# Normalising batch 0 in four pieces, and a later tanh for batch 1, in a transport and expert block on one core

## The chip, the core and the metric

The kernel runs on one core of one Trainium2 chip. The metric is the device time of one execution in microseconds (us). Three executions of the kernel before took 219.3, 219.49 and 220.21 us; the median is 219.49. All data is fp32.

## What is computed

`x` holds 2 batches of 128 channels and 1024 positions. Cut to what matters:

```
xn = layernorm over channels (x)
q, k, v = W xn + b                         # 128 channels each
C = q k^T / sqrt(128)                      # 1024 x 1024, per batch
u = logm - logsumexp(C, rows);  w = logm - logsumexp(C + u, columns)
x = x + exp(C + u + w) v
t = tokens of x;  g = layernorm(t) Wg + bg
top 2 of 8 experts, softmax over the two
t = t + sum over the two: weight * (gelu(layernorm(t) W1[e] + b1[e]) W2[e] + b2[e])
```

The products take two passes each on TensorE, so the trace counts two MATMUL for one.

## The kernel before, in words

The program is written by hand: for each engine one list of instructions, in the order in which that engine runs them, and semaphores between them. There is no planner, so the order in a list is the order of the work, and a wait holds everything behind it in the same list.

**Start.** SP loads `x` in four halves of 512 columns (L304). For batch 0, halves u = 0 and 1, `norm_mean` (L461) multiplies by a matrix of 1/128 into a PSUM bank of `ps_a`, `centre` (L901, VectorE) subtracts, `norm_square` (L745, ScalarE) squares, `norm_var` (L468, TensorE) sums the squares in the same bank, `norm_seed` (L752, ScalarE) takes Ln (L756), Exp (L760) and Square (L762) as a first guess, and `norm` (L907, VectorE) refines it in three operations (L911, L914, L919) into `xn`. The lists go stage by stage: both means, then both variances; both squares, then both seeds. TensorE begins with `keep_warm(5)` and, between the variances and the first query and key products, runs `keep_warm(6)`: products whose results nobody reads (L598). `gate_mean` (L496) writes the mean of the gate's weights into `ps_o`.

`qk_product(u, w)` (L472) makes queries (w = 0) or keys (w = 1) of half u, in the order QK_ORDER = (0,0), (0,1), (1,1), (1,0); ScalarE copies each to `qk_hi` (L767) and VectorE adds the low part (`qk_low`, L292). `v_product` (L485) makes the values.

**Transport.** For each batch, `row_logits` (L508, three products of high and low parts), VectorE's scaling and minimum (L945), ScalarE's Exp (L775), the logsumexp spread over the partitions (`copy_lse`, which waits for `pads_in` in batch 0), then the transposed matrix column by column and `plan_v` (L541). Batch 1 is normalised within batch 0's columns, batch 0 is routed within batch 1's rows.

**Experts.** The token rows are sorted by expert into tiles of 128 rows, 23 tiles for each batch: POOL scatters the rows to DRAM (L436), SP loads a tile (L330), and step p of the loop runs, on TensorE, `hidden(p)` (L693), `tokens(p + 2)` (a transpose, L593) and `outputs(p - 1)` (L702); on ScalarE, `step(p)`: `gelu(p)` (L867), `copy_tokens(p + 2)` (L860) and, in steps 2 to 5, two `route_norm` (L810); on VectorE, `add_bias(p - 2)` (L1201), `within(p, 0)`, `first_weights(p + 2)` (L1124, the copy of a tile's expert weights), `within(p, 1)`. POOL scatters each result (L442).

The routing of batch 1 is done within the first steps: `route_pick` on VectorE in step 2 (its last operation, L1071, gives the difference of the two best logits), `route_gate` on ScalarE ahead of step 3 (Tanh, L820), `route_rank` on TensorE in step 4 (L579 to L583), `route_weights` on VectorE at (4, 0), `route_slots` at (5, 0) (L1073 to L1087), `route_map` at (6, 1). POOL's order: four result scatters, a wait for `gate_wt_done` (the end of `route_weights`), the 16 scatters of batch 1's rows, which wait for `slots_done`, then the other result scatters.

The lines around ScalarE's wait:

```
def route_gate(b):                        # ScalarE
    act.wait_ge(gate_diff, b + 1)
...
for p in range(STEPS):
    if p == 3:
        route_gate(B - 1)
    step(p)
```

Of the kernel before, what the change touches and what calls it, by code (L numbers as in the profile page):

```python
# [13 lines left out]
P = 128  # L14
# [4 lines left out]
def metaformer_block(  # L19
# [38 lines left out]
    with ExitStack() as ctx:  # L58
# [152 lines left out]

        N_X = 2 * B
        ROW_BUFS = 3

# [140 lines left out]
        def _(pool):  # L355
# [61 lines left out]
            pool.tensor_copy(n_nos[:, :], n_nos.bitcast(I32)[:, :]).then_inc(nos_set, 1)  # L417
            pool.wait_ge(norm_done, N_X)
            for k in range(TOP):
# [40 lines left out]
        def _(pe):  # L460
            def norm_mean(u):  # L461
                h = u % 2
                pe.wait_ge(x_in[u], 16)
                if u >= 2:
                    pe.wait_ge(v_done, 2)
                pe.matmul(ps_a[:, h, :], mean_w[:, :], x_sb[:, u // 2, cols(h)], start=True, stop=True).then_inc(mean_mm, 1)  # L466

            def norm_var(u):  # L468
                pe.wait_ge(sq_done, u + 1)
                pe.matmul(ps_a[:, u % 2, :], mean_w[:, :], sq[:, u % 2, :], start=True, stop=True).then_inc(var_mm, 1)  # L470

            def qk_product(u, w):  # L472
                pe.wait_ge(norm_done, u + 1)
                if u == 0 and w == 0:
                    pe.wait_ge(conv_in, 16 * 3)
                if (u, w) == (2, 1):
                    pe.wait_ge(norm_done, N_X)
# [30 lines left out]
            def row_logits(b, i):  # L508
                if i == 0:
                    pe.wait_ge(q_split, 2 * b + 1)  # L510
                    pe.wait_ge(k_split, 2 * (b + 1))
                if i == NT // 2:
                    pe.wait_ge(q_split, 2 * (b + 1))
                if b >= 1 and i < 2:
                    pe.wait_ge(negz_done, b * NT + i - 1)
                if i == 2:

                    pe.wait_ge((gate_centred, gate_copied)[b], 1)
                if i >= ROW_BUFS:
                    pe.wait_ge(row_min_done, b * NT + i - ROW_BUFS + 1)  # L520
                logits(row_buf(i), 0, 1, b, i).then_inc(row_mm, 1)
# [78 lines left out]
            pe.wait_ge(norm_consts, 1)  # L600
            keep_warm(5, ps_o[:, 1, 0:P])
            for piece in (norm_mean, norm_var):
                for u in range(2):
                    piece(u)
            gate_mean()
            keep_warm(6, ps_o[:, 1, 0:P])
            for u, w in QK_ORDER[0:4]:
                qk_product(u, w)
            v_product(0)
            for b in range(B):  # L610
# [9 lines left out]
                if b + 1 < B:  # L620
                    norm_mean(2 * b + 2)
                if b == 0:
# [8 lines left out]
                if b + 1 < B:  # L631
                    norm_mean(2 * b + 3)
                    norm_var(2 * b + 2)
                else:
                    keep_warm(5, ps_a[:, 1, 2 * P:3 * P])
                for i in range(NT):
# [6 lines left out]
                    if b + 1 < B:  # L643

                        u = 2 * b + 2
                        if i == 0:
                            norm_var(u + 1)
# [90 lines left out]
        def _(act):  # L738
# [5 lines left out]

            def norm_square(u):  # L745
                h = u % 2
                act.wait_ge(cen_done, u + 1)
                if u >= 2:
                    act.wait_ge(seed_done, u - 1)
                act.activation(sq[:, h, :], cen[:, h, :], ACT.Square).then_inc(sq_done, 1)  # L750

            def norm_seed(u):  # L752
                h = u % 2
                act.wait_ge(var_mm, u + 1)

                act.activation(sq[:, h, :], ps_a[:, h, :], ACT.Ln, bias=eps_col[:, :]).then_inc(seed_step, 1)  # L756
                act.wait_ge(seed_step, 2 * u + 1)
                if u >= 2:
                    act.wait_ge(norm_done, u - 1)
                act.activation(rstd0[:, h, :], sq[:, h, :], ACT.Exp, scale=-0.5).then_inc(seed_step, 1)  # L760
                act.wait_ge(seed_step, 2 * u + 2)
                act.activation(rvar0[:, h, :], rstd0[:, h, :], ACT.Square).then_inc(seed_done, 1)  # L762

# [37 lines left out]
            def route_norm(b, i):  # L801

                if i == NT // 2:
                    if b == 0:
                        act.wait_ge(norm_done, N_X)
# [16 lines left out]
            act.wait_ge(norm_consts, 2)  # L822
            for piece in (norm_square, norm_seed):
                for u in range(2):
                    piece(u)
            for u, w in QK_ORDER[0:4]:
                qk_copy(u, w)
            for b in range(B):
# [12 lines left out]
                if b + 1 < B:  # L841
                    norm_square(2 * b + 2)
                for i in range(NT):
                    col_exps(b * NT + i)
                    if b + 1 < B and i == 0:
                        norm_square(2 * b + 3)
                    if b + 1 < B:
                        u = 2 * b + 2
                        if i in (1, 2):
                            norm_seed(u + i - 1)  # L850
                        if i >= 4:
# [48 lines left out]
        def _(dve):  # L900
            def centre(u):  # L901
                b, h = u // 2, u % 2
                dve.wait_ge(x_in[u], 16)
                dve.wait_ge(mean_mm, u + 1)
                dve.tensor_tensor(cen[:, h, :], x_sb[:, b, cols(h)], ps_a[:, h, :], ALU.subtract).then_inc(cen_done, 1)

            def norm(u):  # L907

                h = u % 2
                dve.wait_ge(seed_done, u + 1)  # L910
                dve.scalar_tensor_tensor(newt[:, h, :], ps_a[:, h, :], EPS_C, rvar0[:, h, :], ALU.add, ALU.mult)\  # L911
                    .then_inc(newt_step, 1)
                dve.wait_ge(newt_step, 2 * u + 1)
                dve.scalar_tensor_tensor(newt[:, h, :], newt[:, h, :], 3.0, rstd0[:, h, :], ALU.subtract, ALU.mult)\  # L914
                    .then_inc(newt_step, 1)
                dve.wait_ge(newt_step, 2 * u + 2)
                if u >= 2:
                    dve.wait_ge(v_mm, u - 1)
                dve.scalar_tensor_tensor(xn[:, h, :], cen[:, h, :], -0.5, newt[:, h, :], ALU.mult, ALU.mult)\  # L919
                    .then_inc(norm_done, 1)  # L920
# [14 lines left out]
            dve.tensor_tensor(gate_wc[:, :], gate_w_sb[:, :], ps_o[:, 0, 0:E], ALU.subtract).then_inc(gate_centred, 1)  # L935
            for u, w in QK_ORDER[0:4]:
# [196 lines left out]
            for b in range(B):  # L1133
# [21 lines left out]
                if b + 1 < B:  # L1155
                    centre(2 * b + 2)
                copy_lse(b, 1)
                for i in range(NT):
                    col_logit(b * NT + i)
                    if b + 1 < B and i == 1:  # L1160
                        centre(2 * b + 3)
                    if i >= 1:
                        scale_v(b * NT + i - 1)
                    if b + 1 < B:
                        u = 2 * b + 2
                        if i in (3, 4):
                            norm(u + i - 3)
                        if i == 5:
# [70 lines left out]
            def within(p, place):  # L1239
# [96 lines left out]
```

## Time and profile before

| | before |
|---|---|
| profiled execution | 219.49 us |
| its span | 217.6 us |
| median of three runs | 219.49 us |
| TensorE (PE) busy | 204.1 us, 94% |
| VectorE (DVE) busy | 133.5 us, 61% |
| ScalarE (ACT) busy | 127.1 us, 58% |
| chain that ended last | PE 78%, DVE 13%, issue 5%, ACT 2% |

Times in the trace are microseconds from the start of the span; "mean" columns are nanoseconds. PEld is TensorE's load of the stationary operand, SPq and POOLq are queues that issue transfers. In a timeline the brackets at the end of a line give the idle time of the engine before the instruction and what ended it. The chain follows the work that ended last back from the end, each step to what released it. PEclk is the granted TensorE clock as a share of the full 2.4 GHz.

### The profile page before, as it was taken

The numbers are of one execution on the slowest core, as the hardware profiler recorded it, in microseconds if no ns is written. First come the engines' busy times: TensorE is split into PE (matmuls) and PEld (weight loads), VectorE is DVE, ScalarE is ACT, GpSimd is POOL, SyncE is SP. The second block draws the span as 40 slices with busy tenths as digits, with TensorE's granted clock in tenths as the row PEclk, the third lists the DMA queues.
The fourth block names the chain that finished last, engine by engine and source line by source line (L and its number), as shares of the span: only waits on it lengthen the run. The fifth ranks groups of instructions, "written<-read, shape, count | busy, mean of one in ns | idle before, by whom it ended". The sixth has DMA issues, their size and how long they took to land.

```text
span 217.6 us, 4574 instructions
## 1 busy us (share of the span) xinstructions
PE 204.1 (94%) x1340; PEld 168.2 (77%) x1340; DVE 133.5 (61%) x412; ACT 127.1 (58%) x352; POOL 83.9 (39%) x169
## 2 busy tenths in 40 slices
PE   8979997999999987899997799999999999999994
PEld 4428883646477766565597799999999999999894
DVE  0397969597578996967478364333333346566733
ACT  2753786946314675644644656666776666676550
POOL 8700000000003137772003347777777777554000
PEclk9999999999999999999999679999999999999999
DMA  5999999400000001112640011114652181112252
GB/s 148 273 189 151 236 347 386 145 0 0 3 0 0 0 17 49 49 61 59 137 111 14 27 35 52 52 52 118 155 145 89 48 243 51 41 36 89 90 164 96
DMA packets 26679, 21.54 MB, mean 99 GB/s; under 512 B 3840, under 2 KB 22528, under 8 KB 26656
## 3 DMA queue, kind: packets, MB, share of 16 engines
q1 hardware_dynamic: 23712, 16.30, 30.4%
q0 software_dynamic: 2368, 4.89, 6.7%
q8 instruction: 11, 0.18, 0.3%
q10 hardware_dynamic: 576, 0.08, 0.2%
q14 instruction: 12, 0.10, 0.2%
HBM read 11.21 MB, written 10.04 MB: 98 GB/s over the span
## 4 chain that ended last, share of the span: by engine, by line
PE 78%; DVE 13%; issue 5%; ACT 2%; DVEq 0%; POOL 0%; ACTq 0%; POOLq 0%
PE ps_s L702 19%; PE ps_s L693 18%; PE ps_o L548 12%; PE ps_s L504 5%; PE ps_s L530 5%; DVE s_rows L945 3%; PE ps_o L593 2%; PE ps_o L504 2%; PE ps_a L482 2%; PE ps_a L493 2%; PE ps_a L466 1%; PE ps_o L598 1%; DVE top_at L1060 1%; PE ps_a L583 1%; PE ps_a L682 1%
## 5 line engine op out<-in xcount | busy, mean ns | idle before, releaser
L867 ACT ACTIVATE plan<-ps_s,w_now 128x128 f32<-128x128 f32 x184 | 52.6, 370 | 33.4 <-PE ps_s L693 33.4
L442 POOL DMA_INDIRECT ys_scratch<-s_rows,qk_hi x42 | 40.8, 973 | 39.0 <-DVE s_rows L1201 31.6
L702 PE MATMUL ps_s<-w_sb,plan 128*128 x368 | 50.3, 281 | 0.2 <-ACT plan L867 0.2
L693 PE MATMUL ps_s<-xt_sb,w_now 128*128 128x128 f32 x368 | 50.0, 280 | 0.0
L702 PEld LDWEIGHTS ps_s<-w_sb,plan 128*128 128x128 f32 x368 | 46.1, 197 | 0.7 <-issue 0.4
L693 PEld LDWEIGHTS ps_s<-xt_sb,w_now 128*128 128x128 f32 x368 | 45.7, 195 | 0.6 <-DVE w_now L1124 0.2
L1201 DVE TENSOR_TENSOR s_rows<-ps_s,b_sb 128x128 f32<-128x128 f32 x46 | 13.4, 292 | 42.7 <-PE ps_s L702 42.2
L436 POOL DMA_INDIRECT xs_scratch<-seeds,slot_of x32 | 30.8, 964 | 19.2 <-issue 11.6
L548 PE MATMUL ps_o<-plan,vs_sb 128*128 128x512 f32 x64 | 30.5, 598 | 2.2 <-ACT plan L798 1.8
L775 ACT ACTIVATE plan<-s_rows,row_min 128x1024 f32<-128x1024 f32 x16 | 18.4, 1151 | 15.7 <-DVE s_rows L945 15.4
L798 ACT ACTIVATE plan<-negz,col_min 128x1024 f32<-128x1024 f32 x16 | 18.3, 1143 | 12.5 <-PE ps_o L548 8.2
L968 DVE CUSTOM_DVE_ANT_0 negz<-ps_s,lse_bc 128x1024 f32<-128x1024 f32 x16 | 19.4, 1221 | 5.3 <-PE ps_s L530 5.0
L530 PEld LDWEIGHTS ps_s<-ident,s_rows 128*128 128x128 f32 x128 | 14.6, 141 | 9.1 <-issue 5.8
L1124 DVE COPY w_now<-w_sb 128x516 f32 x46 | 20.0, 436 | 1.1 <-issue 1.1
L548 PEld LDWEIGHTS ps_o<-plan,vs_sb 128*128 128x128 f32 x64 | 10.9, 190 | 11.9 <-issue 9.5
L530 PE MATMUL ps_s<-ident,s_rows 128*128 128x128 f32 x128 | 16.6, 274 | 1.8 <-DVE col_min L968 1.0
L945 DVE TENSOR_SCALAR_CACHE_REDUCE s_rows<-ps_s 128x1024 f32<-128x1024 f32 x12 | 14.6, 1223 | 1.9 <-PE ps_s L504 1.4
L421 POOL CAST seeds<-token_nos 128x8 f32<-128x8 int32 x2 | 0.4, 200 | 38.7 <-DVE xn L919 38.7
L593 PE MATMUL ps_o<-ident,qk_hi 128*128 128x128 f32 x44 | 12.2, 278 | 2.3 <-ACT xt_sb L860 2.3
L860 ACT ACTIVATE xt_sb<-ps_o 128x128 f32<-128x128 f32 x44 | 13.0, 296 | 0.0
L593 PEld LDWEIGHTS ps_o<-ident,qk_hi 128*128 128x128 f32 x44 | 6.4, 145 | 2.6 <-issue 2.5
L504 PE MATMUL ps_s<-qk_hi 128*128 128x512 f32 x24 | 8.2, 423 | 0.0
(168 smaller groups left out, 261.6 us busy)
## 6 DMA issues: line engine op xcount, KB each, us to landing
w_sb<-w SPq DMA_DIRECT2D x2, 2048.0 KB, 16.7
qk_hi<-xs_scratch SPq DMA_DIRECT2D x23, 65.5 KB, 2.3
qk_hi<-xs_scratch SPq DMA_DIRECT2D x23, 64.5 KB, 2.1
x_sb<-x SPq DMA_DIRECT2D x4, 256.0 KB, 4.6
ys_scratch<-zeros SPq DMA_DIRECT2D x1, 1024.0 KB, 10.3
negz<-ys_scratch SPq DMA_DIRECT2D x4, 256.0 KB, 3.7
lse_bc<-ys_scratch SPq DMA_DIRECT2D x4, 256.0 KB, 4.1
xs_scratch<-negz SPq DMA_DIRECT2D x1, 786.0 KB, 16.5
```

The source lines that it names most:

```text
L436: pool.indirect_dma_start((xs0_dram, xs1_dram)[b], bass.IndirectOffsetOnAxis(slot_of[:, b, k, i:i + 1], 0), xf_rows[:, k, i, 0:C + 1 + 2 * ...
L442: pool.indirect_dma_start((ys0_dram, ys1_dram)[g // TB], bass.IndirectOffsetOnAxis(xs_sb[:, g % ROWS, C:C + 1].bitcast(I32), 0), ys_sb[:, ...
L504: mm = pe.matmul(out[:, h, :], a[:, b, stat, tile(i)], c[:, b, mov, cols(h)], start=(part == 0), stop=(part == 2))
L530: mm = pe.transpose(ps_s[:, i % 2, k // (NT // 2), tile(k % (NT // 2))], s_rows[:, k, tile(i)], ident[:, :])
L548: mm = pe.matmul(ps_o[:, h, :], vs_sb[:, j % 2, :], plan[:, j % 2, cols(h)], start=(i == 0), stop=(i == NT - 1))
L593: pe.transpose(token_bank(g), xs_sb[:, g % ROWS, 0:C], ident[:, :]).then_inc(xs_tr, 1)
L693: mm = pe.matmul(ps_h[:, g % 2, tile(k)], w1_now[:, g % RING, tile(k)], xt_sb[:, g % 2, :], start=True, stop=True)
L702: mm = pe.matmul(ps_y[:, g % 2, :], act_g[:, g % 4, tile(k)], w2_sb[:, bass.ds(expert[g], 1), k, :].rearrange("p o c -> p (o c)"), start=( ...
L867: ins = act.activation(act_g[:, g % 4, tile(k)], ps_h[:, g % 2, tile(k)], ACT.Gelu, bias=w1_now[:, g % RING, H + k:H + k + 1])
L945: dve.tensor_scalar(s_rows[:, j % NT, :], row_buf(j % NT).rearrange("p h n -> p (h n)"), LOGIT_SCALE, BIG, ALU.mult, ALU.min, accum_out=ro ...
L968: dve.tensor_tensor_reduce(out=negz[:, j % 2, :], in0=ps_s[:, j % 2].rearrange("p h n -> p (h n)"), in1=lse_bc[:, j // NT, :], scale=1.0, ...
L1124: dve.tensor_copy(w1_now[:, g % RING, :], w1_sb[:, bass.ds(expert[g], 1), :].rearrange("p o h -> p (o h)"))\
```

## The change

Batch 0's two halves become four pieces of 256 columns (n = 0 to 3), pieces 0 and 1 in the two banks of `ps_a`, 2 and 3 in the two of `ps_o`; batch 1 keeps its halves as pieces 4 and 5. `mean_mm`, `cen_done`, `sq_done` and the others count pieces. The lists take the pieces in a new order. Queries and keys of batch 0 are made in two products of 256 columns, each behind its own piece, into one bank. `keep_warm(6)` goes; `keep_warm(5)` and `gate_mean` write to `ps_s`; row logits 1, not 2, waits for `gate_centred`. For batch 1, the tanh moves from ahead of step 3 into step 4, behind `copy_tokens(6)`, and `route_weights` from (4, 0) to (5, 0), behind `route_slots`.

```diff
+        PIECES = [(0, h, slice(part * HALF // 2, (part + 1) * HALF // 2)) for h in range(2) for part in range(2)]
+        PIECES += [(b, h, slice(0, HALF)) for b in range(1, B) for h in range(2)]
+        EARLY = 4
+        def norm_bank(n):
+            return (ps_a if n < 2 or n >= EARLY else ps_o)[:, n % 2, :][:, 0:PIECES[n][2].stop - PIECES[n][2].start]
...
# TensorE
             def qk_product(u, w):
...
+                if u < 2:
+                    for part in range(2):
+                        n = 2 * u + part
+                        pe.wait_ge(norm_done, EARLY if (u, w) == (1, 0) else n + 1)
+                        mm = pe.matmul(qk_bank(u, w)[:, PIECES[n][2]], conv_wt_sb[:, w * C:(w + 1) * C], of_piece(xn, n),
+                                       start=True, stop=True)
+                    mm.then_inc(qk_mm, 1)
+                    return
...
-                pe.matmul(ps_o[:, 0, 0:E], mean_w[:, :], gate_w_sb[:, :], start=True, stop=True).then_inc(gate_mean_mm, 1)
+                pe.matmul(ps_s[:, 1, 0, 0:E], mean_w[:, :], gate_w_sb[:, :], start=True, stop=True).then_inc(gate_mean_mm, 1)
...
-                if i == 2:
+                if i == (1, 2)[b]:
                     pe.wait_ge((gate_centred, gate_copied)[b], 1)
...
-            keep_warm(5, ps_o[:, 1, 0:P])
-            for piece in (norm_mean, norm_var):
-                for u in range(2):
-                    piece(u)
+            keep_warm(5, ps_s[:, 0, 0, 0:P])
+            norm_mean(0)
+            for n in range(1, EARLY):
+                norm_mean(n)
+                norm_var(n - 1)
+            norm_var(EARLY - 1)
             gate_mean()
-            keep_warm(6, ps_o[:, 1, 0:P])
...
# ScalarE
-            for piece in (norm_square, norm_seed):
-                for u in range(2):
-                    piece(u)
+            norm_square(0)
+            norm_square(1)
+            for n in range(EARLY):
+                norm_seed(n)
+                if n + 2 < EARLY:
+                    norm_square(n + 2)
...
                 if p + 2 < G:
                     copy_tokens(p + 2)
+                if p == 4:
+                    route_gate(B - 1)
                 if 2 <= p < 6:
...
             for p in range(STEPS):
-                if p == 3:
-                    route_gate(B - 1)
                 step(p)
...
# VectorE
-            for piece in (centre, norm):
-                for u in range(2):
-                    piece(u)
+            for n in range(3):
+                centre(n)
+            norm(0)
+            centre(3)
+            for n in range(1, EARLY):
+                norm(n)
...
-                elif (p, place) == (4, 0):
-                    route_weights(b)
...
                 elif (p, place) == (5, 0):
                     route_slots(b)
+                    route_weights(b)
```

## Rows read from the trace of the kernel before

**Rows 1.** Chain of waits in order of time, the start; start us, us, what.
```profile
3.47 1.98 PE ps_a L466 x2
...
13.73 0.70 DVE xn L919
14.48 1.13 PE ps_s L482 x2
...
17.36 1.53 PE ps_s L504 x6
```
**Rows 2.** Timeline of the start; start us, us, then the instruction.
```profile
8.19 0.69 ACT L756 ACTIVATE sq<-ps_a,eps_col 128x512 f32<-128x512 f32 x1
...
8.90 0.63 ACT L760 ACTIVATE seeds<-sq 128x512 f32<-128x512 f32 x1
...
12.43 3.18 PE L482 MATMUL ps_s<-xn,conv_wt_sb 128*128 128x512 f32 x6 [1.55 <-DVE xn L919]
```
**Rows 3.** Chain of waits in order of time, the expert stage.
```profile
124.97 1.91 PE ps_s L693 x8
...
130.43 0.89 PE ps_s L693 x8
...
132.33 0.92 PE ps_s L693 x8
```
**Rows 4.** Timeline of the expert stage's first steps.
```profile
117.39 1.16 PE L693 MATMUL ps_s<-xt_sb,w_now 128*128 128x128 f32 x8
...
119.33 0.21 ACT L820 ACTIVATE gs<-gs 128x8 f32<-128x8 f32 x1 [2.75 <-DVE gs L1071]
...
120.86 0.14 PEld L593 LDWEIGHTS ps_o<-ident,qk_hi 128*128 128x128 f32 x1 [2.50 <-issue]
...
125.00 0.23 DVE L993 TENSOR_TENSOR cmp<-ps_a,tile_starts 128x64 f32<-128x64 f32 x1 [1.53 <-PE ps_a L583]
...
126.61 0.29 DVE L1087 TENSOR_REDUCE slot_of<-gl 128x16 int32<-128x128 f32 x1
```
**Rows 5.** Windows there: stretch, its us, busy us (instructions) of each engine, PEclk, DMA.
```profile
118.00:120.00 2.00, 0.55 (x5) 0.36 (x4) 1.66 (x13) 0.67 (x4) 0.95 (x1) 1.00 0.19 66
120.00:122.00 2.00, 1.11 (x6) 1.03 (x7) 1.41 (x5) 2.00 (x9) 0.90 (x1) 0.82 0.00 0
...
126.00:128.00 2.00, 2.00 (x12) 2.00 (x11) 1.14 (x4) 1.08 (x5) 0.34 (x1) 0.50 0.01 4
```
**Rows 6.** Costliest groups of the page: busy us, mean ns of one, idle before.
```profile
L867 ACT ACTIVATE plan<-ps_s,w_now 128x128 f32<-128x128 f32 x184 | 52.6, 370 | 33.4 <-PE ps_s L693 33.4
...
L1201 DVE TENSOR_TENSOR s_rows<-ps_s,b_sb 128x128 f32<-128x128 f32 x46 | 13.4, 292 | 42.7 <-PE ps_s L702 42.2
...
L1124 DVE COPY w_now<-w_sb 128x516 f32 x46 | 20.0, 436 | 1.1 <-issue 1.1
...
L860 ACT ACTIVATE xt_sb<-ps_o 128x128 f32<-128x128 f32 x44 | 13.0, 296 | 0.0
```
**Rows 7.** Timeline around batch 0's rank products.
```profile
75.35 0.30 PE L579 MATMUL ps_a<-chosen,ones_r 128*128 128x64 f32 x1
...
76.57 0.73 PE L504 MATMUL ps_s<-qk_hi 128*128 128x512 f32 x2
```
**Rows 8.** Timeline of POOL and SP: first row scatter, tile loads, a late result scatter.
```profile
127.66 0.96 POOL L436 DMA_INDIRECT xs_scratch<-seeds,slot_of  x1 [2.46 <-issue]
...
148.89 15.52 SPq L330 DMA_DIRECT2D qk_hi<-xs_scratch  x23
...
185.15 1.09 POOL L442 DMA_INDIRECT ys_scratch<-s_rows,qk_hi  x1 [0.75 <-DVE s_rows L1201]
```
**Rows 9.** Timeline of SP and ScalarE: last issue of the pads, the copy that waits for them.
```profile
10.23 3.60 SPq L311 DMA_DIRECT2D xs_scratch<-lse_bc  x1
...
32.64 0.60 ACT L792 ACTIVATE lse_bc<-ps_o 128x512 f32<-128x512 f32 x1 [0.52 <-PE ps_o L537]
```
**Rows 10.** DMA issues of the page: KB each, median us from issue to landing.
```profile
xs_scratch<-lse_bc SPq DMA_DIRECT2D x1, 720.5 KB, 16.4
```

More of the change, by code:

```diff
@@ L212, in metaformer_block, with x_piece, of_piece, pieces_through @@
         N_X = 2 * B
+        PIECES = [(0, h, slice(part * HALF // 2, (part + 1) * HALF // 2)) for h in range(2) for part in range(2)]
[3 more added lines that the diff above has]
+            return (ps_a if n < 2 or n >= EARLY else ps_o)[:, n % 2, :][:, 0:PIECES[n][2].stop - PIECES[n][2].start]
+        def x_piece(n):
+            b, h, sub = PIECES[n]
+            return x_sb[:, b, h * HALF + sub.start:h * HALF + sub.stop]
+        def of_piece(a, n):
+            return a[:, PIECES[n][1], PIECES[n][2]]
+        def pieces_through(u):
+            return 2 * (u + 1) if u < 2 else EARLY + u - 1
         ROW_BUFS = 3
@@ L460, in _, with norm_mean, norm_var, qk_product @@
         def _(pe):
-            def norm_mean(u):
-                h = u % 2
-                pe.wait_ge(x_in[u], 16)
-                if u >= 2:
[L465 to L473, printed above, removed]
+            def norm_mean(n):
+                pe.wait_ge(x_in[2 * PIECES[n][0] + PIECES[n][1]], 16)
+                if n >= EARLY:
+                    pe.wait_ge(v_done, 2)
+                pe.matmul(norm_bank(n), mean_w[:, :], x_piece(n), start=True, stop=True).then_inc(mean_mm, 1)
+            def norm_var(n):
+                pe.wait_ge(sq_done, n + 1)
+                pe.matmul(norm_bank(n), mean_w[:, :], of_piece(sq, n), start=True, stop=True).then_inc(var_mm, 1)
+            def qk_product(u, w):
+                if u >= 2:
+                    pe.wait_ge(norm_done, pieces_through(u))
                 if u == 0 and w == 0:
@@ L620, in _ @@
                 if b + 1 < B:
-                    norm_mean(2 * b + 2)
+                    norm_mean(EARLY)
                 if b == 0:
@@ L631, in _ @@
                 if b + 1 < B:
-                    norm_mean(2 * b + 3)
-                    norm_var(2 * b + 2)
+                    norm_mean(EARLY + 1)
+                    norm_var(EARLY)
                 else:
@@ L646, in _ @@
                         if i == 0:
-                            norm_var(u + 1)
+                            norm_var(EARLY + 1)
                         if i in (3, 4, 5):
@@ L743, in _, with norm_square, norm_seed @@
             act.preload_act_table_set("natural_log_exp_and_others")
[L745 to L762, printed above, removed]
+            def norm_square(n):
+                act.wait_ge(cen_done, n + 1)
+                if n >= EARLY:
+                    act.wait_ge(seed_done, 2 * (n - EARLY + 1))
+                act.activation(of_piece(sq, n), of_piece(cen, n), ACT.Square).then_inc(sq_done, 1)
+            def norm_seed(n):
+                act.wait_ge(var_mm, n + 1)
+                act.activation(of_piece(sq, n), norm_bank(n), ACT.Ln, bias=eps_col[:, :]).then_inc(seed_step, 1)
+                act.wait_ge(seed_step, 2 * n + 1)
+                if n >= EARLY:
+                    act.wait_ge(norm_done, 2 * (n - EARLY + 1))
+                act.activation(of_piece(rstd0, n), of_piece(sq, n), ACT.Exp, scale=-0.5).then_inc(seed_step, 1)
+                act.wait_ge(seed_step, 2 * n + 2)
+                act.activation(of_piece(rvar0, n), of_piece(rstd0, n), ACT.Square).then_inc(seed_done, 1)
             def qk_copy(u, w):
@@ L804, in route_norm @@
                     if b == 0:
-                        act.wait_ge(norm_done, N_X)
+                        act.wait_ge(norm_done, len(PIECES))
                     else:
@@ L841, in _ @@
                 if b + 1 < B:
-                    norm_square(2 * b + 2)
+                    norm_square(EARLY)
                 for i in range(NT):
@@ L845, in _ @@
                     if b + 1 < B and i == 0:
-                        norm_square(2 * b + 3)
+                        norm_square(EARLY + 1)
                     if b + 1 < B:
@@ L849, in _ @@
                         if i in (1, 2):
-                            norm_seed(u + i - 1)
+                            norm_seed(EARLY + i - 1)
                         if i >= 4:
@@ L900, in _, with centre, norm @@
         def _(dve):
[L901 to L911, printed above, removed]
+            def centre(n):
+                b, h, _ = PIECES[n]
+                dve.wait_ge(x_in[2 * b + h], 16)
+                dve.wait_ge(mean_mm, n + 1)
+                dve.tensor_tensor(of_piece(cen, n), x_piece(n), norm_bank(n), ALU.subtract).then_inc(cen_done, 1)
+            def norm(n):
+                dve.wait_ge(seed_done, n + 1)
+                dve.scalar_tensor_tensor(of_piece(newt, n), norm_bank(n), EPS_C, of_piece(rvar0, n), ALU.add, ALU.mult)\
                     .then_inc(newt_step, 1)
-                dve.wait_ge(newt_step, 2 * u + 1)
-                dve.scalar_tensor_tensor(newt[:, h, :], newt[:, h, :], 3.0, rstd0[:, h, :], ALU.subtract, ALU.mult)\
+                dve.wait_ge(newt_step, 2 * n + 1)
+                dve.scalar_tensor_tensor(of_piece(newt, n), of_piece(newt, n), 3.0, of_piece(rstd0, n), ALU.subtract, ALU.mult)\
                     .then_inc(newt_step, 1)
[L916 to L919, printed above, removed]
+                dve.wait_ge(newt_step, 2 * n + 2)
+                if n >= EARLY:
+                    dve.wait_ge(v_mm, n - EARLY + 1)
+                dve.scalar_tensor_tensor(of_piece(xn, n), of_piece(cen, n), -0.5, of_piece(newt, n), ALU.mult, ALU.mult)\
                     .then_inc(norm_done, 1)
@@ L927, in add_v_bias @@
                                   v_bias[:, :].unsqueeze(1).to_broadcast([P, NT // 2, C]), ALU.add).then_inc(v_done, 1)
-            for piece in (centre, norm):
-                for u in range(2):
-                    piece(u)
+            for n in range(3):
[4 more added lines that the diff above has]
+                norm(n)
             dve.wait_ge(gate_mean_mm, 1)
-            dve.tensor_tensor(gate_wc[:, :], gate_w_sb[:, :], ps_o[:, 0, 0:E], ALU.subtract).then_inc(gate_centred, 1)
+            dve.tensor_tensor(gate_wc[:, :], gate_w_sb[:, :], ps_s[:, 1, 0, 0:E], ALU.subtract).then_inc(gate_centred, 1)
             for u, w in QK_ORDER[0:4]:
@@ L1155, in _ @@
                 if b + 1 < B:
-                    centre(2 * b + 2)
+                    centre(EARLY)
                 copy_lse(b, 1)
@@ L1160, in _ @@
                     if b + 1 < B and i == 1:
-                        centre(2 * b + 3)
+                        centre(EARLY + 1)
                     if i >= 1:
@@ L1166, in _ @@
                         if i in (3, 4):
-                            norm(u + i - 3)
+                            norm(EARLY + i - 3)
                         if i == 5:
```

4 lines of the change are left out of this document (2 added, 2 removed).

## The prediction

> **What bounds the kernel now.** I read the chain of waits first, in order of time, then the timeline of the stretches that the diff touches, then the windows with the granted clock, and last the queues.
>
> The chain at the start is one thread of single operations [rows 1]: TensorE's mean of half 0 at 3.47, VectorE and ScalarE in turn, the last normalised half (`xn`) at 13.73, its first product at 14.48, the first row logits at 17.36. The reader is to see that no transfer and no busy engine sets 17.36, but a line of dependent operations on 512 columns, with TensorE idle 1.55 us at 12.43 [rows 2]. All that follows on that chain is relative to 17.36.
>
> The second place is the expert stage. In steady state one tile costs 1.90 us of TensorE (130.43 to 132.33 [rows 3]). Ahead of that, TensorE ran the hidden product of tile 4 at 117.39 and had no further product until 120.86, 2.50 us idle, while ScalarE sat 2.75 us before the little tanh of batch 1 at 119.33 [rows 4]: `route_gate` stands ahead of step 3's GELU in ScalarE's queue and waits for VectorE's whole choice of experts. In the window 118 to 120 TensorE was busy 0.55 us; the granted clock then went to 0.82 and 0.50, the 1.2 level, and was still 0.50 at 126 to 128 [rows 5]. So eight passes that cost 0.89 elsewhere cost 1.91 at 124.97 [rows 3]. The stall is paid twice: as idle time and as slow products after it.
>
> **The later tanh.** Removed: ScalarE's wait ahead of GELU 3. GELU 3 can start when its product is done, about 116.5 (a tile ahead of 117.39), and `copy_tokens(5)`, for which TensorE stood, ends some 1.3 later (four GELUs that overlap, 0.37 each, and a copy of 0.296 [rows 6]), near 117.8, before tile 4's product ends at 118.28 (117.39 and 0.89).
> From 118.28 TensorE then has: a token transpose and the outputs of tile 3, 1.0, to 119.28; `route_rank`, which needs the choice of experts that VectorE ends just before 119.3 with or without the change; its ten products took 1.22 in batch 0 at the full clock (75.35 to 76.57 [rows 7]), to 120.5; tiles 5 and 6, 3.8, to 124.3. The hidden product of tile 7 starts there, against 130.43: 6.1 us.
> What is late next is VectorE. `route_weights` moves behind `route_slots`, and `first_weights(7)` stands behind both. `route_slots` took 1.90 (125.00 to 126.90 [rows 4]). In the new order it can't start before about 121.5: from 119.3 VectorE has three copies of some 0.43 (0.436 [rows 6]) and two biases of 0.29 [rows 6] to do, with 0.3 of gaps; it ends at 123.4, the two weight operations at 123.8, the copy of tile 7's weights at 124.25: just in time. Behind it come a bias, a copy, tile 8's weights and `route_map` (some 3 us), so the bias that the outputs of tile 7 wait for comes 0.1 to 0.5 late. I take 0.4: **5.7 us gained**. Ends: 6.1 if VectorE is never late; 2.3 if only the idle time goes and the clock falls all the same.
> The queues that are moved past: POOL waits for `gate_wt_done` ahead of batch 1's 16 scatters, so these start after the weights now. The first came at 127.66, 0.76 after the slots [rows 8]; now about 124.5, 3.2 earlier. SP's loads of batch 1's rows (148.89 [rows 8]) move with them to about 145.7. TensorE needs tile 23 near 152 (its place is two tiles ahead of tile 23's product, 14 tiles of 1.90 behind 124.3), which leaves 6 us to land. POOL's backlog of result scatters, which ended where it first waits for VectorE, at 185.15 [rows 8], lasts some three tiles longer and is gone before the last one. Both cost nothing.
>
> **The pieces.** Prices of 256 columns: no row has them, so each is bounded by 128 and 512. VectorE: 0.292 [rows 6] and 0.70 [rows 1], taken 0.43. ScalarE without a bias: 0.296 [rows 6] and 0.63 [rows 2], taken 0.41; with one (Ln): 0.370 [rows 6] and 0.69 [rows 2], taken 0.48. I take the straight line, one third of the way from 128. TensorE: 0.111 per pass of 128 columns (0.89 for eight [rows 3]), so 0.22 for 256, and a two-pass product falls from 1.13 [rows 1] by 0.44 to 0.69. The first mean lies at the 1.2 level (1.98 for the same shape [rows 1]), so there 0.89 goes.
> - First Ln: 8.19 [rows 2], less 0.89 (mean), 0.27 (centring), 0.22 (square), 0.44 (variance): 6.37.
> - From there ScalarE is the bound: four Ln at 0.50 (0.02 ahead of a dependent one, as 8.19 to 8.90 [rows 2]), four Exp at 0.44, six squares at 0.33, since a next independent one overlaps some 0.08, and 0.08 for the last: 5.8. The square of piece 3 waits about 0.2, since VectorE normalises piece 0 before it centres piece 3. Last seed at 12.4.
> - VectorE's three operations on piece 3: 1.35, to 13.75, against 14.43 (13.73 and 0.70): 0.7 gained.
> - The product of the second half then has 256 columns left instead of 512: 0.44 gained. The other product and the value product follow unchanged, and the low parts of the keys come at the same moment as TensorE is free.
> Sum: **1.1 us**, so the first row logits near 16.2. At the prices of 128 columns it would be about 3 gained, at those of 512 about 4 lost. The parts on PSUM `ps_o` and the moved gate mean cost nothing: row logits 1 wait for `gate_centred`, which is done right after piece 3. The pads, the only transfer with a fixed time on the way, were issued last at 10.23 [rows 9] and landed 16.4 later [rows 10], at 26.6; the copy that waits for them starts at 32.64, released by TensorE [rows 9]: 6 us of cover, 1.1 used.
>
> **A rule against it.** On the line between the rows half the columns cost 0.43 on VectorE, well over half of 0.70 [rows 1, 6]. The Trainium skill, "VectorE: DVE Perf Modes", section "The TRN2 errata", says that each instruction on SBUF data pays a fixed latency and advises tiles of 512 elements or more; its table makes 256 columns 0.40 us on ScalarE (0.36 from PSUM), an estimate. By these figures the four Ln would be 0.1 shorter each and the start 0.5 better; by the advice alone the start should lose (rival 3).
>
> **Sum.** The profiled execution took 219.49, its span 217.6 and 1.9 around it; the median of the runs is 219.49 too. 219.49 - 5.7 - 1.1 = **212.7**.
>
> **Rivals.**
> 1. *The clock falls in the start.* Six warming products go, and TensorE is left with short products and gaps up to 1.4 us between them. For it: an idle stretch of 2.5 was followed by the fall [rows 4, 5]. Against: 1.55 idle at 12.43 was not. Price: as after 121, nearly 7 us at half rate, 3.4 lost: 216.1. Chance 0.10.
> 2. *VectorE becomes the bound of steps 5 to 8*, because slots, weights and map stand together ahead of tiles' weights: 1.5 more lost, 214.2. For it: the margin is 0.05 us at tile 7. Against: of 1.90 a tile VectorE needs 0.29 and 0.44 [rows 6], so it regains 1.1 with each. Chance 0.12.
> 3. *The pieces cost more than the line*: near the price of 512 columns, the start loses up to 4 instead of gaining 1.1: to 217.8. Against: three engines' rows at 128 columns lie far below. Chance 0.04.
> 4. *The later tanh doesn't do what it says*: TensorE meets another wait of the same length at `route_rank`, and the clock falls; only about 2 are gained: 216.4. Against: the choice of experts ends as TensorE gets there. Chance 0.05.
> 5. *Slower*: the clock falls in the start and stays at the 1.2 level through batch 0's row logits. It decides from 13.6 us of dense products at half rate on, where it eats 6.8. Price: 20 us of such work lose 10: 222.7. Against: after 121 the level was back by 130.43 [rows 3]. Chance 0.03.
>
> **Numbers.** Forecast 0.66; the rivals 0.34. A difference of 0.5%, 1.1 us, is about what a measurement of this kernel can tell from no change. Faster by more than that: forecast and rivals 1 to 4, but for 0.04 of these where two come together: 0.93; within it, that 0.04; slower, rival 5, 0.03. The range reaches down to the better prices of a piece (2.8 gained instead of 1.1, 211.0) and up to rival 1 (216.1); it takes in rival 2 and leaves out the worse half of 3, then 4 and 5, and a share of the forecast, under 0.2 in all.
>
> **What would show it.** The first row logits between 15.8 and 16.6; ScalarE without a gap over 0.3 between the first Ln and the last square; TensorE at 2.4 from 6 us on. In the expert stage no idle time over 0.5 on TensorE between tiles 3 and 7, a granted clock of 1.00 throughout, tanh after the copy of tile 6, and 1.90 us a tile from tile 5. The forecast is wrong if the clock column shows the 1.2 level anywhere after the first 6 us, if hidden products wait for VectorE's weight copies, or if a wait for POOL's transfers appears at tile 23.

## The result, and the profile after

Five executions of the changed kernel took 213.93 to 214.49 us, median 214.23; five of the kernel before, beside them, 219.3 to 222.45, median 219.49. The ratio is 0.973, 95% interval 0.967 to 0.979. The profiled execution took 213.93, its span 211.9.

The page's busy times and the shares of the chain by engine:

```profile
PE 201.1 (95%) x1344; PEld 168.2 (79%) x1344; DVE 134.6 (64%) x420; ACT 128.4 (61%) x360; POOL 84.7 (40%) x169
...
PE 79%; DVE 11%; issue 6%; ACT 2%; POOL 0%; DVEq 0%; ACTq 0%; POOLq 0%
```

TensorE is busy for 3.0 us less, with four instructions more: what went is mostly slow products behind the stall. The page of before has a clock row that dips to 6 and 7 tenths in two slices of 40; the page of after has no such row at all.

The chain of waits of the changed kernel, start and expert stage (start us, us, what). Line numbers have moved by some 25: L483 and L487 are mean and variance, L938, L941 and L946 the three operations of `norm`, L530 the row logits, L720 the hidden products.

```profile
3.48 1.23 PE ps_a L483 x2
...
5.79 1.23 PE ps_a L487 x2
...
7.05 0.48 ACT sq L781
...
8.91 0.90 DVE newt L941
...
14.99 0.70 PE ps_s L504 x2
...
17.44 1.52 PE ps_s L530 x6
...
120.61 1.00 PE ps_s L720 x8
...
124.51 0.97 PE ps_s L720 x8
...
126.48 0.89 PE ps_s L720 x8
```

Two differences tell the whole result. The first row logits start at 17.44, against 17.36 [rows 1]: the four pieces gained nothing. The hidden product of tile 7 starts at 124.51, against 130.43 [rows 3]: from row logits to tile 7 it is 107.07 us instead of 113.07, so the later tanh is worth 6.0. Behind tile 7 the span has 87.4 us left (211.9 less 124.51), before it had 87.2; with the old start and the later tanh it is 87.2 too (e1, e5), so the 0.2 is not the tanh's. In the spans the gain is 5.7; in the medians it is 5.3.

Windows of the changed kernel there, columns as in [rows 5]:

```profile
118.00:120.00 2.00, 2.00 (x21) 2.00 (x20) 1.69 (x13) 1.91 (x9) 0.95 (x1) 1.00 0.19 64
120.00:122.00 2.00, 2.00 (x19) 2.00 (x19) 1.80 (x9) 1.09 (x5) 0.84 (x1) 1.00 0.05 14
...
126.00:128.00 2.00, 2.00 (x20) 2.00 (x19) 1.61 (x6) 1.42 (x7) 1.39 (x3) 1.00 0.13 34
```

TensorE is busy for all of every window at a granted clock of 1.00, where it had 0.55 of 2.00 busy and then a clock of 0.50.

The timeline of the changed kernel, start and expert stage:

```profile
8.45 0.42 DVE L938 SCALAR_TENSOR_TENSOR newt<-ps_a,seeds 128x256 f32<-128x256 f32 x1
8.48 1.04 POOL L435 CAST n_nos<-n_nos 128x1024 f32<-128x1024 int32 x1
...
8.91 0.89 DVE L941 SCALAR_TENSOR_TENSOR newt<-newt,seeds 128x256 f32<-128x256 f32 x1
...
10.62 0.42 ACT L776 ACTIVATE sq<-cen 128x256 f32<-128x256 f32 x1 [0.49 <-DVE cen L933]
...
119.81 0.23 ACT L845 ACTIVATE gs<-gs 128x8 f32<-128x8 f32 x1
...
122.81 0.28 DVE L1117 TENSOR_REDUCE slot_of<-gl 128x16 int32<-128x128 f32 x1
...
123.58 0.43 DVE L1154 COPY w_now<-w_sb 128x516 f32 x1
...
123.85 0.99 POOL L454 DMA_INDIRECT xs_scratch<-seeds,slot_of  x1 [0.47 <-DVE seeds L1145]
```

In the expert stage the tanh at 119.81 has no bracket, so it shows no wait; slots end at 123.09, tile 7's weights at 124.01, 0.50 ahead of the product that reads them on the chain. In the start one line stands out: L941 at 8.91 takes 0.89 where the same operation on the other pieces takes 0.42 to 0.44, and POOL's cast of `n_nos` runs beside it, from 8.48 to 9.52. In the kernel before VectorE had nothing to do while that cast ran, as the window of before shows (0.00 busy in the third column):

```profile
8.00:10.00 2.00, 1.95 (x11) 1.33 (x11) 0.00 (x0) 1.89 (x4) 1.45 (x2) 1.00 1.23 230
```

### The profile page after: what moved, and what is told of

The parts are those of the page before. It is cut to its first block, busy times and chain, and to the rows that moved or that the text cites. A ratio compares the mean times of both kernels' runs of the same rounds, so it can differ in the third digit from the quotient of the medians.

```text
span 211.9 us, 4600 instructions
## 1 busy us (share of the span) xinstructions
PE 201.1 (95%) x1344; PEld 168.2 (79%) x1344; DVE 134.6 (64%) x420; ACT 128.4 (61%) x360; POOL 84.7 (40%) x169
## 4 chain that ended last, share of the span: by engine, by line
PE 79%; DVE 11%; issue 6%; ACT 2%; POOL 0%; DVEq 0%; ACTq 0%; POOLq 0%
PE ps_s L720 19%; PE ps_s L729 19%; PE ps_o L574 12%; PE ps_s L530 5%; PE ps_s L556 5%; PE ps_o L619 2%; DVE s_rows L975 2%; PE ps_o L530 2%; PE ps_a L519 2%; PE ps_a L508 2%; PE ps_s L624 1%; DVE newt L941 1%; PE ps_a L709 1%; PE ps_a L487 1%; PE ps_a L483 1%
## 5 line engine op out<-in xcount | busy, mean ns | idle before, releaser
L729 PE MATMUL ps_s<-w_sb,plan 128*128 x368 | 49.0, 276 | 0.2 <-ACT plan L895 0.2
L720 PE MATMUL ps_s<-xt_sb,w_now 128*128 128x128 f32 x368 | 49.2, 277 | 0.0
L720 PEld LDWEIGHTS ps_s<-xt_sb,w_now 128*128 128x128 f32 x368 | 44.8, 192 | 0.6 <-DVE w_now L1154 0.2
L729 PEld LDWEIGHTS ps_s<-w_sb,plan 128*128 128x128 f32 x368 | 44.7, 192 | 0.7 <-issue 0.4
L556 PE MATMUL ps_s<-ident,s_rows 128*128 128x128 f32 x128 | 16.6, 274 | 1.8 <-DVE col_min L998 1.0
L422 POOL TENSOR_TENSOR rsq<-rsq 128x8 f32<-128x8 f32 x3 | 0.6, 200 | 19.4 <-DVE rsq L1052 19.3
L530 PE MATMUL ps_s<-qk_hi 128*128 128x512 f32 x24 | 8.2, 422 | 0.0
```

The lines of the kernel that those rows point to most:

```text
L530: mm = pe.matmul(out[:, h, :], a[:, b, stat, tile(i)], c[:, b, mov, cols(h)], start=(part == 0), stop=(part == 2))
L556: mm = pe.transpose(ps_s[:, i % 2, k // (NT // 2), tile(k % (NT // 2))], s_rows[:, k, tile(i)], ident[:, :])
L720: mm = pe.matmul(ps_h[:, g % 2, tile(k)], w1_now[:, g % RING, tile(k)], xt_sb[:, g % 2, :], start=True, stop=True)
L729: mm = pe.matmul(ps_y[:, g % 2, :], act_g[:, g % 4, tile(k)], w2_sb[:, bass.ds(expert[g], 1), k, :].rearrange("p o c -> p (o c)"), start=( ...
```

## The experiments

The theory ahead of them: the whole gain is the later tanh; the pieces gain nothing because of the cast beside VectorE and because TensorE's short products run at the lower level for longer than forecast. The rivals were that the pieces do contribute, that 256 columns simply cost more than assumed, and that the order of slots and weights does part of the work. Runs e1 to e4 were measured beside one set of runs of the kernel before (eleven, 216.2 to 222.84, median 220.16); one of these, at 216.2, stands apart from the other ten, and no ratio is given. Runs e5 to e8 were measured beside another set (eleven, 219.42 to 221.61, median 219.46). Distances "from row logits to tile 7" are taken on the chain of waits, as above; they leave out whatever the start did.

**e1: the later tanh alone**, on the kernel before.

```diff
 # ScalarE
                 if p + 2 < G:
                     copy_tokens(p + 2)
+                if p == 4:
+                    route_gate(B - 1)
...
-                if p == 3:
-                    route_gate(B - 1)
                 step(p)
...
 # VectorE
-                elif (p, place) == (4, 0):
-                    route_weights(b)
...
                     route_slots(b)
+                    route_weights(b)
```

> The kernel before with the second part of the change alone: tanh behind the copy of tile 6 in step 4, the weights behind the slots. Theory: the whole gain comes from here. In the trace of the changed kernel the hidden product of tile 7 stands at 124.51 against 130.43, 5.9 us, and the first row logits at 17.44 against 17.36; so 219.49 - 5.9 = 213.6, no 1.2 level in the windows from 118 to 130. Rival: the start carries 1.1 of the gain as forecast and the later stage only 4.2: 215.3.

Measured: 213.89 us (213.46 to 215.34, six executions), no slower than the whole change. Chain of waits of e1:

```profile
18.07 1.53 PE ps_s L504 x6
...
125.21 0.90 PE ps_s L693 x8
```

From row logits to tile 7 it is 107.14, as in the whole change. The rival that the pieces carry part of the gain falls. The start of this execution was late, 18.07 instead of 17.36, and its timeline shows why: the second mean, whose half of `x` landed at 5.75, still ran slowly,

```profile
5.79 1.77 PE L466 MATMUL ps_a<-x_sb,mean_w 128*128 128x512 f32 x2 [0.31 <-DMA x_sb<-x]
```

where a two-pass product of that size takes 1.13 at the full clock [rows 1]. So the moment at which TensorE comes to the full clock in the start differs between executions of one and the same start, and moves 17.36 by 0.7.

**e2: the pieces alone**, the changed kernel with the tanh and the weights put back.

```diff
 # ScalarE
-                if p == 4:
-                    route_gate(B - 1)
...
+                if p == 3:
+                    route_gate(B - 1)
                 step(p)
...
 # VectorE
+                elif (p, place) == (4, 0):
+                    route_weights(b)
...
                     route_slots(b)
-                    route_weights(b)
```

> The changed kernel with tanh and weights put back: the four pieces alone. Theory: the start gains nothing, first row logits within 0.4 of 17.4, time 219.5 within 0.6, and the stall of 2.5 us on TensorE and the 1.2 level after it are back. Rival (the forecast's term of 1.1 holds when the stage behind isn't changed too): first row logits near 16.2, 218.4.

Measured: 219.64 (216.46 to 219.84, six), the pieces alone gain nothing that this measurement can tell. The six are in two groups, 216.46 and 216.58 against four of 219.62 to 219.84. The profiled execution is one of the first group. Its chain of waits and its windows:

```profile
17.67 1.53 PE ps_s L530 x6
...
121.16 0.30 PE ps_o L619
...
127.45 0.90 PE ps_s L720 x8
```

```profile
11.00:13.00 2.00, 2.00 (x7) 1.64 (x7) 1.41 (x5) 1.87 (x6) 0.00 (x0) 0.55 1.26 168
13.00:15.00 2.00, 2.00 (x7) 1.65 (x6) 1.93 (x6) 0.88 (x2) 0.00 (x0) 0.59 1.25 213
...
120.00:122.00 2.00, 0.84 (x6) 0.76 (x7) 1.48 (x6) 2.00 (x9) 0.62 (x1) 1.00 0.11 37
122.00:124.00 2.00, 2.00 (x20) 2.00 (x20) 0.85 (x4) 1.62 (x6) 0.60 (x2) 1.00 0.09 33
```

The stall is there (the token transpose that came at 120.86 before comes at 121.16), but here the granted clock stays at 1.00 behind it, which the expectation had not foreseen. The distance from row logits to tile 7 is 109.78. That parts the old 113.07 into two prices: the stall by itself 2.7 (109.78 less 107.07), the slow products behind it 3.3. The group at 219.6 and one execution of the kernel before, measured beside it, fit: that one took 216.2 at a mean granted clock of 1.000, the other ten 219.67 to 222.84 at 0.977 to 0.984. Read by these times and clocks, the fall is usual behind this stall, not certain; the idle time itself was the same, 2.33 us here and 2.34 in the profile of before by TensorE's own line (the 2.50 of [rows 4] is that of its operand load).

In the start of this execution the clock did fall, to 0.55 and 0.59 of the full clock in the stretch from 11 to 15. The timeline shows what stood ahead of it (its last line is the stall):

```profile
8.49 1.12 POOL L435 CAST n_nos<-n_nos 128x1024 f32<-128x1024 int32 x1
...
8.75 1.14 DVE L946 SCALAR_TENSOR_TENSOR xn<-cen,newt 128x256 f32<-128x256 f32 x1
...
10.72 0.78 PE L487 MATMUL ps_o<-sq,mean_w 128*128 128x256 f32 x2 [1.87 <-ACT sq L776]
...
121.16 0.30 PE L619 MATMUL ps_o<-ident,qk_hi 128*128 128x128 f32 x1 [2.33 <-ACT xt_sb L888]
```

The cast again lengthens the VectorE operation beside it, this time another one (L946, 1.14 instead of 0.42); centring of piece 3 and its square come late by as much, and TensorE is idle 1.87 us.

**e3: POOL's cast behind the pieces**, the changed kernel with one wait added.

```diff
             pool.wait_ge(token_set, 2)
+            pool.wait_ge(norm_done, EARLY)
             pool.tensor_copy(n_nos[:, :], n_nos.bitcast(I32)[:, :]).then_inc(nos_set, 1)
```

> The changed kernel with POOL's cast of 1024 column numbers held until batch 0's pieces are normalised. In the changed kernel VectorE's second operation on piece 0, with two inputs in SBUF, took 0.89 us instead of 0.42 while that cast ran (8.48 to 9.52). Theory: the two get in each other's way; without the overlap the operation takes 0.42, the centring of piece 3 comes 0.47 earlier, ScalarE's wait ahead of its square goes, first row logits 0.4 to 0.5 earlier where the clock rises at the same moment, time 213.8. Rival: the 0.89 has another cause (it was held by its input): it stays at 0.89 and the time at 214.2.

Measured: 213.31 (212.58 to 214.96, six). Timeline and chain of e3 (its lines are one further on):

```profile
8.42 0.42 DVE L942 SCALAR_TENSOR_TENSOR newt<-newt,seeds 128x256 f32<-128x256 f32 x1
...
8.88 0.42 DVE L947 SCALAR_TENSOR_TENSOR xn<-cen,newt 128x256 f32<-128x256 f32 x1
...
13.97 2.27 DVE L314 SCALAR_TENSOR_TENSOR qk_lo<-ps_s,qk_bias,qk_hi 128x512 fp32r<-128x512 f32 x3
...
14.12 1.04 POOL L436 CAST n_nos<-n_nos 128x1024 f32<-128x1024 int32 x1 [5.71 <-DVE xn L947]
```

```profile
16.49 1.53 PE ps_s L531 x6
...
123.60 0.92 PE ps_s L721 x8
```

With the cast away both operations take 0.42, and the row logits start at 16.49, 0.87 ahead of [rows 1] and 0.95 ahead of the changed kernel. Not all of the 0.95 is the cast: in this execution TensorE also came to the full clock earlier, so that the first Ln starts at 6.56 and not at 7.05. From there to the row logits it is 9.93 us here and 10.39 in the changed kernel, and these 0.46 are the cast (0.89 less 0.42 is 0.47). The medians differ by 0.9, but the two kernels were not measured beside each other.

**e4: the stall filled**, the kernel before with ten products of two passes each in TensorE's queue where it stood still; nobody reads their results.

```diff
+                if p == 4:
+                    pe.wait_ge(gate_copied, 2)
+                    keep_warm(10, ps_o[:, 0, 2 * P:3 * P])
                 if p + 2 < G:
                     tokens(p + 2)
```

> The kernel before with ten products of 128 columns, read by nobody, in TensorE's wait between the hidden product of tile 4 and the token transpose of tile 6; the wait itself stays. It parts the stall from what follows it. Theory: the stall is paid twice; the granted clock now stays at 1.00, TensorE still can't go on before 120.9, and the hidden product of tile 7 comes near 126.9 instead of 130.43: 219.49 - 3.5 = 216.0. Rival: the slow products after the stall are hidden behind VectorE's slots anyway, or the clock falls in spite of the products: no gain, 219.5.

Measured: 216.88 (216.07 to 217.75, four). Chain and windows of e4:

```profile
18.66 1.53 PE ps_s L504 x6
...
119.84 2.23 PE ps_o L598 x20
122.17 0.30 PE ps_o L593
...
128.46 0.89 PE ps_s L693 x8
```

```profile
122.00:124.00 2.00, 1.91 (x17) 1.75 (x16) 1.06 (x3) 2.00 (x9) 0.96 (x1) 1.00 0.07 27
```

The token transpose waits as long as ever (122.17, with the whole execution 1.30 later than before from the start on), but TensorE is not idle meanwhile, the clock stays at 1.00, and from row logits to tile 7 it is 109.80. That is e2's 109.78 by another way: without the idle time the fall came in none of the four (mean granted clock 0.999 or 1.000), and 3.3 of the 6.0 are the clock's.

**e5: the weights stay.** As e1, but only the lines of ScalarE; `route_weights` stays at (4, 0), ahead of the slots.

```diff
                     copy_tokens(p + 2)
+                if p == 4:
+                    route_gate(B - 1)
...
-                if p == 3:
-                    route_gate(B - 1)
                 step(p)
```

> The kernel before with the tanh moved alone; the weights of batch 1 stay at (4, 0) on VectorE, ahead of tile 6's weight copy. Theory: the tanh ends near 120.0 and VectorE reaches (4, 0) near 120.4, so it doesn't wait; the hidden product of tile 7 stands 107.1 us after the first row logits, as in the changed kernel, and the time is that of the second part alone, 213.9 within 0.5. Rival: the move of the weights matters; VectorE waits for the tanh, tile 6's and 7's weights come late and 0.5 to 1 is lost: 214.4 to 214.9, with TensorE idle ahead of the hidden product of tile 6 or 7.

Measured: 214.65 (213.63 to 215.47, four), ratio 0.977, interval 0.972 to 0.982. Chain of e5:

```profile
17.34 1.53 PE ps_s L504 x6
...
124.43 0.89 PE ps_s L693 x8
```

The distance is 107.09, the same as with the weights behind the slots. In the profiled execution, 214.06, the order on VectorE buys nothing: TensorE is busy for all of the windows from 116 to 134, and the tanh is the whole of the second part. The median lies in the range that the rival gave (214.4 to 214.9), but through the two executions of 215.24 and 215.47, which were not profiled.

**e6: the changed kernel once more**, no edit, to see whether the collision in the start comes again.

> The changed kernel once more, beside the next two on the same chip. Theory: the moment at which the clock rises in the start differs from one execution to the next; so the first row logits can stand anywhere from 17.0 to 18.0, the collision of VectorE with POOL's cast is there in every profile (one operation on piece 0 takes 0.8 to 1.2 instead of 0.42), median 214.2. Rival: the late rise (about 9.4) belongs to the order of the pieces and is there again at the same moment.

Measured: 213.86 (213.28 to 215.61, six), ratio 0.975, interval 0.971 to 0.980. Timeline of e6:

```profile
8.48 1.04 POOL L435 CAST n_nos<-n_nos 128x1024 f32<-128x1024 int32 x1
...
8.86 0.94 DVE L941 SCALAR_TENSOR_TENSOR newt<-newt,seeds 128x256 f32<-128x256 f32 x1
```

It does, at the same operation, and the first row logits are at 17.44 again. TensorE's products of 256 columns kept the durations of the lower level up to 9.3 here, as in the first profile of this kernel, though e2, with the same start, had left it by 5.7 (its first variance took 0.70 at 5.69). That lateness therefore isn't a fixed property of the pieces, and what sets it stays open.

**e7: e3 with TensorE's gap filled**, four products that nobody reads, ahead of the last variance.

```diff
                 norm_var(n - 1)
+            keep_warm(4, ps_s[:, 0, 0, 0:P])
             norm_var(EARLY - 1)
```

> The cast held back, and four products read by nobody ahead of the variance of piece 3, in TensorE's longest wait of the start. With the pieces alone the clock fell near 11 us in the profiled execution, behind 1.87 us idle, and the products of queries and keys ran at the 1.2 level until near 14. Theory: with the cast away and the wait filled the clock doesn't fall there, first row logits 16.4 to 17.2 by the moment of the first rise, median 213.0. Rival: the fill delays the variance of piece 3 or has no effect: median as with the cast held back alone, 213.3, or more.

Measured: 212.68 (212.46 to 214.9, six), ratio 0.969, interval 0.965 to 0.974, the lowest median of all. Chain and timeline of e7:

```profile
16.38 1.52 PE ps_s L531 x6
...
123.47 0.94 PE ps_s L722 x8
```

```profile
8.72 1.05 PE L625 MATMUL ps_s<-mean_w 128*128 128x128 f32 x8
10.04 0.70 PE L488 MATMUL ps_o<-sq,mean_w 128*128 128x256 f32 x2 [0.26 <-ACT sq L778]
```

TensorE's wait ahead of the last variance is 0.26 instead of 1.15 in e3, and five of the six executions lie within 0.25 us at a mean granted clock of 0.999 or more. The sixth took 214.9 at 0.992, so the fill does not rule a lower clock out.

**e8: e7 with all four pieces centred first**, since ScalarE waited 0.49 us for piece 3 in the changed kernel and still 0.18 in e7.

```diff
-            for n in range(3):
+            for n in range(EARLY):
                 centre(n)
             norm(0)
-            centre(3)
```

> The kernel of the row above, and VectorE centres all four pieces before it normalises piece 0, so that ScalarE doesn't wait for piece 3. Theory: ScalarE's square of piece 3 comes up to 0.25 earlier and the rest of the start with it where the clock rises early; where it rises late the mean of piece 3 is late and nothing is gained: median 212.9. Rival: the bound is ScalarE's sum of operations and not that wait: 213.0, no difference.

Measured: 213.38 (212.43 to 214.18, six), ratio 0.971, interval 0.968 to 0.975. Chain and timeline of e8:

```profile
16.13 1.53 PE ps_s L531 x6
...
123.22 0.97 PE ps_s L722 x8
```

```profile
9.34 0.40 ACT L778 ACTIVATE sq<-cen 128x256 f32<-128x256 f32 x1
```

ScalarE's wait is gone (the square carries no bracket), and the row logits start 0.25 ahead of e7's and 1.23 ahead of [rows 1]. In the medians nothing of it shows: this one is 0.70 above e7's, and six executions that spread over 1.7 us can't tell 0.25.

## Why the prediction was right and where it failed

The forecast was 212.7; the median is 214.23, inside the range and 1.5 above. One term of the two was right, the other came to nothing. That the range held the result is luck in part: it left room upwards for a falling clock and for VectorE behind slots and weights, not for what happened in the start. Of the 1.5, 1.2 are in the profiled execution (213.93); the other 0.3 is what the other executions took longer, and what that was isn't shown.

**The later tanh: right, 0.3 too small.** 5.7 forecast, 6.0 measured. The steps came as put down: rank products at 119.35, slots 121.21 to 123.09 (121.5 to 123.4 forecast), weights' end 123.56 (123.8), the copy of tile 7's weights done at 124.01 (124.25), the product at 124.51. The 0.3 is mostly the term "I take 0.4" for VectorE's lateness behind tile 7. Up to tile 7 the forecast had 6.1, and 6.0 came; behind it nothing was lost (87.2 us left in e1 and e5 as before), since slots began 0.3 earlier than assumed. The lower end, 2.3, was for idle time that goes while the clock still falls; e2 and e4 part the two prices, 2.7 and 3.3, and show that the second hangs on an idle stretch and comes with most executions. The queues that were costed at nothing held: POOL's first scatter at 123.85 (124.5), the loads of batch 1's rows from 145.42 (145.7), and no wait on TensorE between tiles 3 and 7.

**"The pieces": the step that failed.** 1.1 forecast, -0.08 in the profile. Its unit prices were right: 256 columns took 0.41 to 0.44 on VectorE (0.43), 0.42 on ScalarE (0.41), 0.46 to 0.48 for Ln (0.48), 0.70 for the product (0.69). On the rule that was weighed there: the Trainium skill, "VectorE: DVE Perf Modes", section "The TRN2 errata", has a table by which 256 columns take ScalarE an estimated 0.40 us from SBUF and 0.36 from PSUM, and advises tiles of 512 elements or more. The 0.40 agrees with the 0.42 here, the 0.36 doesn't agree with the 0.46 to 0.48 that Ln took from PSUM, and the loss that the advice alone would mean did not come: with the cast moved the first row logits are 0.87 to 1.23 earlier than with pieces of 512 (e3, e7, e8).

What failed is what the sum left out, two things that make up 1.14 of the 1.24 between 16.2 and 17.44:
- *The lower level lasted longer.* "First Ln" took the 1.2 level for the first mean alone and said 2.4 "from 6 us on". The first variance, at 5.79, took 1.23 too, the duration of the first mean, where 0.69 was counted; with 0.14 more for the mean, the first Ln came at 7.05 instead of 6.37: 0.68. The clock row shows 1.00 for these windows, so the level is read from the durations here: the same product takes 0.70 at 14.99, and up to 9.3 the products follow each other by 0.85, in e3 by 0.43. In e3's execution, with the same products ahead of it, the first Ln was at 6.56, and e2's start was early too: the pieces don't force the delay, though both profiles of the changed kernel have it. What sets it stays open.
- *POOL's cast.* "From there ScalarE is the bound" counted VectorE's operations at their own price. The change moves the first `norm` from 10.23 (VectorE's timeline of before) to 8.45, into a stretch where POOL casts 1,024 columns and VectorE used to stand idle; L941 lost 0.47, piece 3 was centred late, ScalarE waited 0.49 instead of the 0.2 forecast, and from the first Ln to the row logits it took 10.39 instead of 9.83. Without the cast (e3) the same stretch took 9.93, so the cast is 0.46 of the 0.56, and 0.10 are left. The forecast's working named no engine beside VectorE in that stretch.

The Trainium skill, "SBUF — State Buffer", section "SBUF: two separate sides", says that VectorE and GpSimd (POOL) share a pair of SBUF ports as a lock held for a whole instruction, that the one that starts first gets it, and that a VectorE operation with two SBUF inputs is shut out by a GpSimd one that reads SBUF. The trace agrees on which operations are held: begun beside the cast, L941 and L946, with two inputs in SBUF, took 0.89, 0.94 and 1.14; in e3 the cast ran from 14.12 beside the low parts of queries and keys, one input of which is in PSUM, and three of these took 2.27 together, as in the changed kernel with no cast beside them. In e2 L941 began 0.20 ahead of the cast and took its usual 0.43. How long they are held agrees less well: all three ended 0.28 after the cast's recorded end (9.80 after 9.52 here and in e6, 9.89 after 9.61 in e2), less than their own 0.42.

**The rivals.** Rival 1, the clock falling in the start, is not what the profile of the changed kernel shows, which has 1.00 in every window. It did happen in e2 with the same start, behind 1.87 us idle, at a smaller price than the 3.4 put down: 17.67 against e3's 16.49, 1.2 with the cast's part in it. Whether it is behind the longest executions of the changed kernel isn't shown: two of the first five (214.49 and 214.14) and four of e6's six had a mean granted clock of 0.992, those of e6 took 215.61, 215.2, 213.7 and 213.9, and none of the six was profiled. Rival 2 named 214.2, close to the median, but by chance, as its mechanism didn't come: behind tile 7 the next hidden products follow by 1.97 and 1.91 (126.48, 128.39). Rival 3 falls with the unit prices, rival 4 with 107.07 and e1. Rival 5 would show the lower level in the clock row through the row logits of batch 0, and none of the profiles does.

Of the signs that the prediction asked for, those of the expert stage all came (no idle TensorE, a granted clock of 1.00, some 1.90 a tile), and those of the start missed: row logits between 15.8 and 16.6, no gap of ScalarE over 0.3, and TensorE at 2.4 from 6 us on. All three come true in e3, where the cast is out of the way and the level rose early: row logits at 16.49, a largest wait of 0.18 between the first Ln and the last square, and a variance of 0.70 at 5.82.

## What to carry to other kernels

An operation that is moved earlier must be priced in the stretch where it lands: list what every other engine does there, POOL's preparations too, and move what nobody needs yet. A stall of TensorE can cost more than its length (here 2.7 and 3.3 us of slow products behind it), and its cause may be a 0.2-us operation that waits in another engine's queue ahead of what TensorE needs: look there first. When two parts of a change are measured as one, a chain of waits with one fixed mark between them (here the first row logits) gives each part its own price to 0.1 us, where the medians spread by 1 us and more.

## What the hardware showed that was not expected

- A cast on POOL stretches VectorE operations with two SBUF inputs from 0.42 to 0.89, 0.94 and 1.14 us, and is itself stretched little or not at all (1.04, 1.04 and 1.12; 1.04 in the kernel before, where VectorE stood idle). Operations with one input in PSUM keep their time beside it (2.27 for three in e3).
- The moment at which TensorE's products reach the durations of the full clock in the start varies between executions, from before 5.7 us (e2) to 9.3 (the changed kernel), though in the latter TensorE had no gap over 0.25 us from 0.97 until then. The same old start gives first row logits at 17.36, 18.07 and 18.66. What sets the moment stays open.
- The fall behind a stall of 2.3 us is not certain: it is in the profile of before (2.34 us idle), not in that of e2 (2.33); it costs 3.3 us when it comes.
- The best version by its median, e7, is the change with the cast moved and the gap filled: 212.68, 1.2 below the changed kernel measured beside it (e6), with intervals of the ratio that overlap (0.965 to 0.974 and 0.971 to 0.980).
